# Query product of the first layer's cross attention: two 64-column tiles on two token blocks

**Trace summary.** How to read it: one execution, slowest core, us unless ns; L and a number is a source line. 1 busy time by engine, 2 the same in 40 slices (tenths; PEclk the granted TensorE clock), 3 DMA queues, 4 the chain that set the end, 5 groups by cost and what they waited for, 6 DMA issues and landing times. The chain is left out here.

```text
span 2926.4 us, 54489 instructions
## 1 busy us (share of the span) xinstructions
PE 2624.7 (90%) x17640; PEld 1761.8 (60%) x17640; DVE 1688.8 (58%) x2614; ACT 1238.2 (42%) x2354; POOL 1434.0 (49%) x1203
## 2 busy tenths in 40 slices
PE   4257999899999999999999999899988859999997
PEld 1013666555555555555555564577756648888887
DVE  3997666555555555555555322366645466666665
ACT  3112111245555555555555411244334436666654
POOL 0452555545666665666665400144435346665664
PEclk8567999889999999999999999999979879999998
DMA  2352000000000000000000010000000026555554
GB/s 70 85 151 55 26 25 25 24 9 11 10 12 14 10 10 10 10 12 14 10 10 11 15 51 0 2 1 0 0 2 0 9 77 168 153 169 150 166 161 134
DMA packets 88650, 137.19 MB, mean 47 GB/s; under 512 B 14789, under 2 KB 63285, under 8 KB 88598
## 3 DMA queue, kind: packets, MB, share of 16 engines
q1 hardware_dynamic: 88598, 136.49, 16.6%
HBM read 134.14 MB, written 2.31 MB: 47 GB/s over the span
## 5 line engine op out<-in xcount | busy, mean ns | idle before, releaser
L990 ACT ACTIVATE b_pt<-ps 125x448 f32<-125x448 f32 x768 | 399.9, 545 | 515.3 <-PE ps L1549 493.0
L1253 POOL TENSOR_TENSOR b_sum<-b_pt 125x448 f32<-125x448 f32 x384 | 431.2, 1143 | 266.6 <-PE ps L1574 245.5
L665 DVE TENSOR_REDUCE b_mx<-ps 112x1 f32<-112x500 f32 x768 | 460.7, 668 | 147.0 <-PE ps L1529 147.0
L1565 PE MATMUL ps<-b_pt,b_kvr 125*64 125x448 f32 x1536 | 331.0, 552 | 0.4 <-ACT q_ctx L878 0.4
L1547 PE MATMUL ps<-q_all,b_khi 128*125 (+1 forms) x768 | 300.2, 391 | 0.6 <-ACT b_q L980 0.6
L1529 PE MATMUL ps<-b_khi,b_q 96*112 96x500 f32 x768 | 291.9, 424 | 2.8 <-DVE b_klo L659 2.8
L1549 PE MATMUL ps<-b_q,b_klo 128*125 128x448 f32 x768 | 281.4, 366 | 0.0
L1359 POOL TENSOR_TENSOR e_gulo<-e_wgu,e_guhi 128x512 fp32r<-128x512 f32 x136 | 191.9, 1412 | 171.5 <-ACT e_guhi L878 169.9
L1835 PE MATMUL ps<-e_xhi,e_guhi 128*128 (+1 forms) x544 | 201.3, 370 | 10.4 <-issue 10.4
L1835 PE MATMUL ps<-e_xhi,e_gulo 128*128 (+1 forms) x544 | 201.0, 369 | 0.0
L1835 PE MATMUL ps<-e_xlo,e_guhi 128*128 (+1 forms) x544 | 200.4, 368 | 0.0
(11 more groups left out here) (243 smaller groups left out, 5177.4 us busy)
## 6 DMA issues: line engine op xcount, KB each, us to landing
e_wgu<-in_W_exp SPq DMA_DIRECT2D x136, 256.0 KB, 2.7
e_tw<-route_rows SPq DMA_DIRECT2D x136, 224.0 KB, 3.4
e_wd<-in_W_exp SPq DMA_DIRECT2D x136, 128.0 KB, 2.5
b_kv<-in_ctx SPq DMA_DIRECT2D x32, 375.0 KB
m_bb<-bc_rows SPq DMA_DIRECT2D x16, 672.0 KB, 6.6
m_cc<-bc_rows SPq DMA_DIRECT2D x16, 672.0 KB, 4.6
a_wq<-in_Wq SPq DMA_DIRECT2D x16, 128.0 KB, 2.1
a_wo<-in_Wo_T SPq DMA_DIRECT2D x16, 128.0 KB, 2.1
```

The costliest lines, as they stand in the source:

```text
L665: v.tensor_reduce(b_mx3[:, j, k // 3, k % 3:k % 3 + 1], ps[0:TILE, k % 3, 0:4 * KP], AX.X, ALU.max).then_inc(b_mxd.sem, 1)
L990: nc.scalar.activation(b_pt[:, c % 4, CHUNK * g:CHUNK * g + CHUNK], ps[0:KP, 3 + (2 * c + g) % 3, 0:CHUNK], ACT.Exp).then_inc(b_exp.sem, 1)
L1253: ins = p.tensor_tensor(b_sum[:, half], b_pt[:, 2 * u % 4, half], b_pt[:, 2 * u % 4 + 1, half], ALU.add)
L1565: ins = mm(ps[64 * g:64 * g + 64, 6, 0:CHUNK], b_kvr[:, c, :], b_pt[:, c % 4, CHUNK * g:CHUNK * g + CHUNK], start=c == 0, stop=c == KC - 1 ...
```

**Old kernel.**

| what | value |
|---|---|
| time, median of 3 runs | 2939.71 us (2936.46 to 2942.05) |
| the profiled execution's own time | 2928.26 us |
| its span | 2926.4 us |
| mean granted TensorE clock, share of full speed | 0.938 |
| PE busy | 2624.7 us (90%) |
| DVE busy | 1688.8 us (58%) |
| POOL busy | 1434.0 us (49%) |
| ACT busy | 1238.2 us (42%) |

**Task.**

```python
q_hk = (hidden_q @ Wq.T).reshape(Bv, Sv, H, K)
q_big = jnp.einsum('bshk,hkq->bshq', q_hk, w_kc_q)          # 192 wide
q_big = _apply_rope(q_big, sin_q[None, :, None, :], cos_q[None, :, None, :])
...
q_r = jnp.einsum('bshq,hqr->bhsr', q_big, W_qr)
k_r = jnp.einsum('bld,hdr->bhlr', kv_r, W_kr)
scores = jnp.einsum('bhsr,bhlr->bhsl', q_r, k_r)
attn = jax.nn.softmax(scores, axis=-1)
ctx_c = jnp.einsum('bhsl,bld->bhsd', attn, kv_r)
```

**Modification.** The weights `a_w2` keep one copy of their 64 columns. The query products of two token blocks are formed together after every second latent product, as a 64-column tile for each block: the even block goes to PSUM rows 0 to 63 and the odd one to rows 64 to 127 of the same bank, and the matmuls alternate between the two. ScalarE copies the even block once, into the lower half of `q_all`, and the odd one twice, into both halves. VectorE takes the rest of a block one block later than before, from the half in which the block lies.

```diff
--- before.py
+++ after.py
@@ -155,7 +155,7 @@
     after_q = cursor[0]
     a_whi = sb("a_whi", [128, 2, KD, DCQ], F32R)
     a_wlo = sb("a_wlo", [128, 2, KD, DCQ], F32R)
-    a_w2 = sb("a_w2", [HALFQ, 2, 2, 2, DC])
+    a_w2 = sb("a_w2", [HALFQ, 2, 2, DC])
     a_prod = sb("a_prod", [HALFQ, 2, 4, CHUNK])
     a_rot = sb("a_rot", [HALFQ, 2, 2, CHUNK])
     cursor[0] = xn_base
@@ -606,10 +606,12 @@
         dve.wait_ge(w_ld[1].sem, w_ld[1].at(16))
         def query_rest(i, v_):
 
-            j, c = v_ // NCH % 2, v_ % NCH
+            j, c, e = v_ // NCH % 2, v_ % NCH, v_ % 2
             dve.wait_ge(a_qhi.sem, a_qhi.at(8 * i + v_ + 1))
-            rest = q_all[64:128, 2 * i + v_ // NCH, CHUNK * c:CHUNK * c + CHUNK]
-            v.tensor_tensor(rest, ps[64:128, 4 + c % 2, 0:CHUNK], rest.bitcast(F32), ALU.subtract
+            cols = slice(CHUNK * c, CHUNK * c + CHUNK)
+            head = 2 * i + v_ // NCH
+            v.tensor_tensor(q_all[64:128, head, cols], ps[64 * e:64 * e + 64, 4 + c // 2, 0:CHUNK],
+                            q_all[64 * e:64 * e + 64, head, cols].bitcast(F32), ALU.subtract
                             ).then_inc(a_qev.sem, 1)
 
         def weights_rest(h, j):
@@ -639,8 +641,8 @@
                             ps[0:HALFQ, 2 * q + half, 0:CHUNK].rearrange("p (b s) -> p b s", s=S),
                             a_rope[:, tab, :].unsqueeze(1).broadcast_to([HALFQ, 8, S]), ALU.mult)
                     ins.then_inc(a_pr.sem, 1)
-                    if j or c > 1 or not first:
-                        query_rest(i, 4 * j + c - 2)
+                    if j or c > 2 or not first:
+                        query_rest(i, 4 * j + c - 3)
                     if c == 1 and not (last and j == 1):
                         weights_rest(2 * i + j + 1, 1 - j)
 
@@ -648,8 +650,8 @@
         with dve.Fori(1, H // 2 - 1) as i:
             rotate(i)
         rotate(H // 2 - 1, last=True)
-        query_rest(H // 2 - 1, 6)
-        query_rest(H // 2 - 1, 7)
+        for v_ in (5, 6, 7):
+            query_rest(H // 2 - 1, v_)
 
 
         def keys_rest(b, j):
@@ -941,8 +943,7 @@
 
             act.wait_ge(a_prep.sem, a_prep.at(2 * pair + j + 1))
             copy(a_whi[:, j, :, :], ps[:, 6, 0:KD * DCQ].rearrange("p (k n) -> p k n", k=KD))
-            for e in range(2):
-                copy(a_w2[:, j, :, e, :], ps[0:HALFQ, 7, 0:2 * DC].rearrange("p (k n) -> p k n", k=2))
+            copy(a_w2[:, j, :, :], ps[0:HALFQ, 7, 0:2 * DC].rearrange("p (k n) -> p k n", k=2))
             copy(w3[64 * j:64 * j + 64, pair, :], ps[64 * j:64 * j + 64, 7, 256:512]).then_inc(a_prep_ev.sem, 1)
 
         def queries_out(i, last):
@@ -952,8 +953,11 @@
                     if c == 0 and not (last and j == 1):
                         weights_out(i + j, 1 - j)
                     act.wait_ge(a_qq.sem, a_qq.at(u + 1))
-                    copy(q_all[:, 2 * i + j, CHUNK * c:CHUNK * c + CHUNK], ps[:, 4 + c % 2, 0:CHUNK]
-                         ).then_inc(a_qhi.sem, 1)
+                    cols = slice(CHUNK * c, CHUNK * c + CHUNK)
+                    src = ps[64 * (c % 2):64 * (c % 2) + 64, 4 + c // 2, 0:CHUNK]
+                    if c % 2:
+                        copy(q_all[64:128, 2 * i + j, cols], src)
+                    copy(q_all[0:64, 2 * i + j, cols], src).then_inc(a_qhi.sem, 1)
 
         act.wait_ge(xt_rdy.sem, xt_rdy.at(2 * NT))
         for c in range(NCH):
@@ -1474,21 +1478,22 @@
                     ins = mm(ps[0:HALFQ, 2 * q + half, 0:CHUNK], w, x, start=n == 0, stop=n == len(parts) - 1)
             ins.then_inc(a_qb.sem, 1)
 
-        def query(i, v_):
-            u, j, q = 8 * i + v_, v_ // NCH % 2, v_ % 2
-            pe.wait_ge(a_rt.sem, a_rt.at(u + 1))
-            pe.wait_ge(a_qev.sem, a_qev.at(u - 1))
+        def queries(i, v_):
+            u, j = 8 * i + v_, v_ // NCH % 2
+            pe.wait_ge(a_rt.sem, a_rt.at(u + 2))
+            pe.wait_ge(a_qev.sem, a_qev.at(u - 2))
             for half in range(2):
-                ins = mm(ps[:, 4 + q, 0:CHUNK], a_w2[:, j, half, :, :].rearrange("p e d -> p (e d)"),
-                         a_rot[:, q, half, :], start=half == 0, stop=half == 1)
-            ins.then_inc(a_qq.sem, 1)
+                for e in range(2):
+                    ins = mm(ps[64 * e:64 * e + 64, 4 + v_ // 2 % 2, 0:CHUNK], a_w2[:, j, half, :], a_rot[:, e, half, :],
+                             start=half == 0, stop=half == 1, skip_group_check=True)
+            ins.then_inc(a_qq.sem, 2)
 
         def two_heads(i, first=False, last=False):
 
             for u in range(2 * NCH):
                 latent(i, u // NCH, u % NCH)
-                if u >= 2 or not first:
-                    query(i, u - 2)
+                if u % 2 and (u >= 3 or not first):
+                    queries(i, u - 3)
                 if u == 1:
                     join(i, 1)
                 if u == NCH + 1 and not last:
@@ -1499,8 +1504,7 @@
         with pe.Fori(1, H // 2 - 1) as i:
             two_heads(i)
         two_heads(H // 2 - 1, last=True)
-        query(H // 2 - 1, 6)
-        query(H // 2 - 1, 7)
+        queries(H // 2 - 1, 6)
 
 
         def key_transposes(nb, nj):
```

**Predicted.** TensorE was taken to bound the query stage, with rotation just over it in pairs without a join: 2.6 us less per head, 42 us over 16, less about 2.5 us at the end, gives 2901 us; predicted 2902, range 2892 to 2916.

**Outcome.** Change in run time: -1.1%.

The changed kernel takes 2906.65 us (median of four runs, 2895.66 to 2914.28) beside 2938.66 us before (now the median of four runs too): a ratio of 0.9886, 95% interval 0.9862 to 0.991, so 26 to 41 us less. The two profiled executions differ alike, 2926.4 us before and 2893.8 us after.

A forecast was written before the change was run, and what follows sets the result against it.

The forecast's parts named there:

- TensorE sets the pace of the stage: Query stage: TensorE needs 17.6 us per head before and 15.0 us after, 42 us less over 16 heads.
- The tiles overlap: Query product: eight matmuls on two 64-column tiles in turn overlap like the attention's value product, which takes 1.65 us.
- A pair of blocks costs 1.65 us of product: Query stage on TensorE: two latent products of 2.44 us plus 1.65 us make 6.5 us per pair instead of 7.9.
- The rotation loop: Query stage: product 1.65 us, about 0.3 until seen, four sums of 1.147 and 0.1 make 6.6 us per pair.
- The stage's end: End of the query stage: two rotations instead of one follow the last product, about 2.5 us more.
- Sum: 39 us less: Whole kernel: 42 us saved over 16 heads, about 2.5 us lost at the query stage's end, giving 2901 us.
- The strongest way to the other side: Query product: tiles do not overlap, eight matmuls take 3.0 us, loop 8.0 us, about 2945 us; slower had chance 0.04.

**Why the prediction was right.**

The forecast was 2902 us (2892 to 2916), faster; measured were 2906.65 us, 32 us or 1.1% less than before. The main cause is the overlap of two 64-column tiles on TensorE, which is the engine that sets the pace of the query stage: the products of two blocks of 448 tokens take 1.72 us on the two tiles together, but 3.22 us on one 64-column tile and 3.25 us on one of 128 columns, by the span of their eight records in the trace. Neither part of the change gives this alone. With 64-column weights for one block at a time the kernel took 2953 us, and with two blocks' products grouped but on 128 columns 2967 us, both slower than the kernel before, which took 2944 us beside them.

- *TensorE sets the pace of the stage, so time saved there is time saved.* Right. A head fell from 17.63 us to 15.28 us, which is 37.6 us over 16 heads; VectorE's and GpSimd's work stayed as it was, and neither became the limit.
- *The tiles overlap, as the attention's value product shows.* Right. The sign could be told from the profile before because the same form was already in the kernel, at the same width and length: eight records of 64 columns in 1.72 us in the attention's value product before, and the same in the query product after.
- *A pair of blocks costs 1.65 us of product on TensorE.* Too low; this is the term that was mis-sized. In the changed kernel a pair without a join of weights takes 6.69 us; less two latent products of 2.44 us that leaves 1.81 us, 0.16 us more than forecast. The forecast took the 1.65 us from the first value matmul to the next operation. By that measure the new product takes the same; the excess stands outside it, 0.09 us in the gap in front of the product and 0.08 us in the first latent step behind it. The gap in front could be read before: the value product starts 0.30 us after the matmul ahead of it, while latent matmuls stand 0.20 us apart. It comes with the change of column width and not with pairing: with the narrow weights on single blocks each block grew by 0.29 us, from 3.94 to 4.23 us, and a pair stands 0.31 us above four steps of 0.375 us. The Trainium skill (TensorEngine Tiling (Array Packing), section Tiling Modes) says that a change of tiling mode drains TensorE. The 0.29 us per change and back agree with that; that a drain is what takes them is not shown.
- *The rotation loop, 6.6 us, is just over TensorE's 6.5 us.* This is the chain from one pair's product through VectorE's and GpSimd's rotation to the next pair's product, and it was to set the pace of pairs without a join. It did not, and that the forecast for such a pair, 6.6 us, lies so near the measured 6.69 us is in part luck. GpSimd started 1.88 us after the product's start and its four sums took 4.50 us, so the last ended after 6.38 us, 0.31 us before the next product. In a pair with a join the sums end 2.30 us before the product, and TensorE leaves the same 0.29 us between its last latent matmul and the product. So TensorE does not wait there; its own work sets the 6.69 us.
- *The stage's end grows by about 2.5 us.* Right in kind: from the last product behind a latent product to the attention's first matmul it was 17.14 us and is 19.28 us, 2.1 us more.
- *Sum: 39 us less.* The query stage gave 34.9 us in the profiled executions, the runs 32.0 us at the median (26 to 41 us by the interval). Pairs that cost 6.69 and 8.59 us instead of the forecast's 6.6 and 8.4 us explain 0.28 us per head, 4.5 us over 16. The 2.3 us by which the rest of the profiled execution is longer is left unexplained, and is small beside the interval.
- *The strongest way to the other side: no overlap with these operands, about 2945 us.* It did not happen. The run that comes nearest to it, pairs on 128 columns, took 2967 us; about 0.6 us of each of its 32 pairs is a wait for VectorE that only this run has.

**What to carry to other kernels.**

Here a product of two equal copies of 64 columns took 1.67 us for one block; with each copy made a column tile with a block of its own it took 1.72 us for two. Where a kernel multiplies by such copies, look in the profile for a product of the same form that already overlaps, and price the new one by it. Count from the end of the work before to the start of the work behind, not from the first record: here going to 64 columns and back cost about 0.3 us each time, so the narrow tile without a partner lost time. Pairing also ties buffers together; check that the chain from one pair's product through the engine that prepares the next one still fits into the time that is left, which here it did by 0.3 us.

**What the runs showed of the hardware.**

- With both matmuls of one tile ahead of both of the other in the program, the products took 1.73 us against 1.72 us with the tiles in turn, and records still started two at a time: the partner 0.013 us after the first record, and 0.007 us with the tiles in turn. On one tile alone records started 0.38 us or more apart. The Trainium skill (TensorE: Matmul & The Clock Gate, section The mechanism) says that matmuls start and end strictly in program order. This run does not fit that if each of a float32 matmul's two records counts as a step on its tile; the records do not name their tile, so which ones start together is inferred and not seen.
- A change from the 96-column latent product to 64 columns and back cost 0.29 us with one tile and 0.31 us with two, at a granted clock of 1.00 of full speed from 320 to 500 us.
- After 4.60 us without work TensorE's last pair of products took 3.25 us instead of 1.72 us; the granted clock from 526 to 530 us was 0.50 of full speed, the lower of its two levels (1.2 GHz of 2.4).
